# Ending a convolution by halves of the features, and summing the columns of W1 on VectorE

## The diff under test

- The convolution ends by half of the features: CONV[c] holds blocks 2c and 2c + 1, and its matmuls are 256 wide instead of 512, twice as many.
- Each half is evicted in two pieces (`add_conv`), split into its high part on ScalarE (`x_hi`) and into its low part on GpSimd (`x_lo_part`; before, VectorE did it). x with the convolution's bias is written to a place of its own.
- TensorE takes chunk 0 of the first products of three units, the mean of the statistics, chunk 0 of the fourth, the variance, and then chunk 1 of all four (`g1_of_conv`). Before, two whole units came first, with the statistics between the matmuls of the second.
- `add_w1`, `column_sums` and the filler matmuls (`stay_busy_beside`) are gone. W1 of passes 8 and 10 is loaded a second time, transposed (`w1t`, 1 MB each), and VectorE sums it in 4 pieces of 128 x 512 each, at the places of `COL_AT`. The first load is put behind weight chunk (4, 2), the second behind chunk (8, 3), where it waits for the first four sums.
- At the start of L3 the mean comes behind the second unit and the variance behind the third. Some low parts of weights move to other units (`LO_AT`).
- The low part of channel pair 2 for the convolution (`conv_lo(OWN - 1)`) moves behind the own pair's last eviction and sums, and its mean and variance come two places of the convolution earlier.

```diff
 LO_AT = {(L0[-1], 3): [(8, 2)], (L2[0], 0): [(9, 1)], (L2[0], 1): [(9, 2)], (L2[0], 2): [(9, 3)], (L2[0], 3): [(10, 0)],
-         (L2[1], 0): [(10, 1)], (L3[0], 0): [(11, 0), (11, 1)], (L3[0], 1): [(11, 2)], (L3[0], 2): [(11, 3)]}
+         (L2[1], 0): [(10, 1)], (L2[1], 3): [(10, 2)], (L3[0], 0): [(11, 0)], (L3[0], 1): [(11, 1)],
+         (L3[0], 2): [(11, 2)], (L3[0], 3): [(11, 3)]}
...
+COL_PIECES = 4
+COL_AT = [(5, 0), (5, 2), (7, 0), (7, 2), (8, 3), (9, 0), (9, 1), (9, 2)]
+W1T_AFTER = [CHUNKS * 4 + 2, CHUNKS * 8 + 3]
...
-                before, k = divmod(q - RAW, CHUNKS)
-                if before in UNSCALED and k < 2:
-                    sp.wait_ge(w1_added, 2 * UNSCALED.index(before) + k + 1)
...
+            def load_w1_rows(i):
+
+                wait(sp, col_done, COL_PIECES * i)
+                sp.dma_start(W1T[:], w1t[i]).then_inc(w1t_in, 16)
...
+                if q in W1T_AFTER:
+                    load_w1_rows(W1T_AFTER.index(q))
...
+            def x_lo_part(E, c):
+
+                if c == 0:
+                    pool.wait_ge(xhi_part, 2)
+                else:
+                    pool.wait_ge(xhi, E + 1)
+                    pool.wait_ge(xlo_part, 2)
+                for own, parity in halves(E):
+                    ins = nc.gpsimd.tensor_tensor(Xl[own, E % 2, c], P1[own, OWN, 2 * c + parity, 1:N + 1],
+                                                  Xh[own, E % 2, c].bitcast(F32), ALU.subtract)
+                    ins.then_inc(xlo if c == 1 and parity == 1 else xlo_part, 1)
...
-            add_w1(L2[0])
             pad(C - 1)
             rstd(JOB_OWN)
+            for c in range(DC):
+                x_lo_part(L2[0], c)
+            pool.wait_ge(xlo, L2[0] + 1)
             rstd(JOB_CONV)
...
-                    for own, parity in halves(E):
-                        act.wait_ge(x2_done, parity + 1)
-                        nc.scalar.activation(Xh[own, E % 2], blocks_of(P1[:, OWN], parity)[own, :, 1:N + 1], ACT.Copy
-                                             ).then_inc(xhi_half if parity == 0 else xhi, 1)
+                    for c in range(DC):
+                        for own, parity in halves(E):
+                            act.wait_ge(x2_done, 2 * c + parity + 1)
+                            nc.scalar.activation(Xh[own, E % 2, c], P1[own, OWN, 2 * c + parity, 1:N + 1], ACT.Copy
+                                                 ).then_inc(xhi if c == 1 and parity == 1 else xhi_part, 1)
                     return
...
+            def column_sum(i, piece):
+
+                dve.wait_ge(w1t_in, 16 * (i + 1))
+                at = slice(HT // COL_PIECES * piece, HT // COL_PIECES * (piece + 1))
+                nc.vector.tensor_reduce(colsum[:, i, at], W1T[:, at], AX.X, ALU.add).then_inc(col_done, 1)
...
-            def add_conv(parity):
-                dve.wait_ge(conv_mm, parity + 1)
-                dve.wait_ge(own_bias, 4 + parity)
-                at = blocks_of(P1[:, OWN], parity)[:, :, 1:N + 1]
-                nc.vector.scalar_tensor_tensor(at, CONV[parity][:].rearrange("p (c n) -> p c n", c=DC),
-                                               own_mean[:, parity:parity + 1], at, ALU.mult, ALU.add
-                                               ).then_inc(x2_done, 1)
-
-            def sums_of_conv(parity):
-                dve.wait_ge(x2_done, parity + 1)
-                sums(OF_CONV, parity, blocks_of(P1[:, OWN], parity)[:, :, 1:N + 1])
+            def add_conv(c):
+                dve.wait_ge(conv_mm, c + 1)
+                for parity in range(2):
+                    dve.wait_ge(own_bias, 4 + 2 * c + parity)
+                    nc.vector.scalar_tensor_tensor(P1[:, OWN, 2 * c + parity, 1:N + 1],
+                                                   CONV[c][:, N * parity:N * (parity + 1)],
+                                                   own_mean[:, parity:parity + 1], with_bias(c)[:, parity], ALU.mult,
+                                                   ALU.add).then_inc(x2_done, 1)
+
+            def sums_of_conv(c):
+                dve.wait_ge(x2_done, 2 * (c + 1))
+                sums(OF_CONV, c, blocks_at(P1[:, OWN], c)[:, :, 1:N + 1])
...
+                    conv_lo(OWN - 1, 0)
                     deviate(JOB_OWN)
+                    conv_lo(OWN - 1, 1)
+                    add_eps(JOB_OWN)
                     w_lo(L2[0], 3)
-                    add_eps(JOB_OWN)
                     row_scales()
                     bias_of_means()
-                    for parity in range(2):
-                        conv_lo(OWN, parity)
-                        edges_lo(parity)
-                    add_conv(0)
-                    sums_of_conv(0)
-                    add_conv(1)
-                    x_lo(E)
-                    sums_of_conv(1)
+                    for c in range(DC):
+                        conv_lo(OWN, c)
+                        edges_lo(c)
+                    for c in range(DC):
+                        add_conv(c)
+                        sums_of_conv(c)
...
-                    w_lo(E, 2)
...
+                if (E, j) in COL_AT:
+                    column_sum(*divmod(COL_AT.index((E, j)), COL_PIECES))
...
+            def g1_of_conv(c, units_of, products=range(3)):
+
+                E, par = L2[0], L2[0] % 2
+                for k in products:
+                    w, xx = ((W1h, Xh), (W1l, Xh), (W1h, Xl))[k]
+                    for j in units_of:
+                        if c == 0 and k == 0 and j >= 2:
+                            pe.wait_ge(x2_done, 2 * (j - 1))
+                        if c == 0 and k == 0 and j % 2 == 0:
+                            wait_high(pe, chunk_no(E, j // 2))
+                        if c == 0 and k == 1 and j % 2 == 0:
+                            wait_low(pe, chunk_no(E, j // 2))
+                        if c == 0 and j == 0 and k != 1:
+                            pe.wait_ge(*((xhi_part, 2) if k == 0 else (xlo_part, 2)))
+                        if c == 1 and j == 0 and k != 1:
+                            pe.wait_ge(*((xhi, E + 1) if k == 0 else (xlo, E + 1)))
+                        for i in range(TPU):
+                            col = slice((TPU * j + i) * PART, (TPU * j + i + 1) * PART)
+                            ins = nc.tensor.matmul(FIRST[j][:, N * i:N * (i + 1)], w[:, par, c, col], xx[:, par, c],
+                                                   start=c == 0 and k == 0 and i == 0,
+                                                   stop=c == 1 and k == 2 and i == TPU - 1)
+                        if c == 1 and k == 2:
+                            ins.then_inc(g1_done, 1)
+
...
+            def conv(g, part, c):
 
                 if part == 0:
-                    pe.wait_ge(chi, 2 * g + parity + 1)
+                    pe.wait_ge(chi, 2 * g + c + 1)
                 else:
-                    pe.wait_ge(clo, 2 * g + parity + 1)
+                    pe.wait_ge(clo, 2 * g + c + 1)
                 for kh in range(KS):
-                    nc.tensor.matmul(CONV[parity][:], BAND[:, parity, g, kh],
-                                     blocks_of(CV[:, g, part], parity)[:, :, kh:kh + N],
-                                     start=g == 0 and part == 0 and kh == 0, stop=False)
-
-            def conv_edges(parity):
-                for blk in range(parity, BLKS, 2):
-                    c = blk // 2
+                    for parity in range(2):
+                        nc.tensor.matmul(CONV[c][:, N * parity:N * (parity + 1)], BAND[:, parity, g, kh],
+                                         CV[:, g, part, 2 * c + parity, kh:kh + N],
+                                         start=g == 0 and part == 0 and kh == 0 and parity == 0, stop=False)
...
+                        if (g, part, c) == (1, 0, 0):
                             mean_over_partitions(JOB_OWN)
-                        if (g, part, parity) == (2, 0, 0):
+                        if (g, part, c) == (1, 1, 0):
                             variance_over_partitions(JOB_OWN)
...
             for E, J in ((L2[0], JOB_CONV), (L3[0], JOB_L2)):
                 if E in L2:
-                    for t in range(0, HT, 2):
-                        column_sums(E, range(t, t + 2))
-                        stay_busy_beside(E)
-                g1(unit(E, 0))
-                g1(unit(E, 1), statistics_of=J)
-                for u in range(unit(E, 2), unit(E + 2, 0)):
-                    g1(u)
+                    g1_of_conv(0, range(UPE - 1))
+                    mean_over_partitions(J)
+                    g1_of_conv(0, range(UPE - 1, UPE))
+                    variance_over_partitions(J)
+                    for j in range(UPE):
+                        g1_of_conv(1, range(j, j + 1))
+                else:
+                    g1(unit(E, 0))
+                    g1(unit(E, 1))
+                    mean_over_partitions(J)
+                    g1(unit(E, 2))
+                    variance_over_partitions(J)
+                    g1(unit(E, 3))
```

(143 more changed lines are left out.)

1 line of the change is left out of this document (removed).

## The computation

```python
# x: (2, 8, 256, 256), float32
x = x + L0(gn(x))      # per channel e: gelu(x[:, e] @ w1[e] + b1[e]) @ w2[e] + b2[e], H = 1024, D = 256
x = x + L1(gn(x))      # 3x3 convolution over all 8 channels, weights sign(w) * mean(|w|), edges repeated
x = x + L2(gn(x))      # as L0, with its own weights
x = x + L3(gn(x))      # as L0, with the exact gelu
# gn: GroupNorm with 4 groups of 2 channels: mean and variance over a pair of channels, and all of 256 x 256
```

## Where the time went without the edit

| what | value |
|---|---|
| time, median of 3 | 181.03 us (180.88 to 196.06) |
| profiled execution: time, span of the slowest core | 179.45 us, 177.7 us |
| spans of the 8 cores | 175.0 to 177.7 us |
| TensorE busy | 171.2 us, 96% of the span |
| VectorE busy | 142.7 us, 80% |
| ScalarE busy | 128.8 us, 72% |
| GpSimd busy | 79.9 us, 45% |
| HBM read | 29.27 MB, 168 GB/s over the span |

### Its profile

One profiled execution on the slowest core, in us unless ns is written; L12 is line 12 of the kernel. 1 busy time (PEld: TensorE's weight loads), 2 busy tenths in 40 slices (PEclk: granted clock), 3 DMA queues, 4 the chain that ended last, 5 costly groups with the idle time before them and its releaser, 6 DMA issues.

```text
span 177.7 us, 3502 instructions; the slowest of 8 cores (175.0 to 177.7 us)
## 1 busy us (share of the span) xinstructions
PE 171.2 (96%) x1308; PEld 166.6 (94%) x1308; DVE 142.7 (80%) x228; ACT 128.8 (72%) x222; POOL 79.9 (45%) x79
## 2 busy tenths in 40 slices
PE   7589999999999999999999999999999999999994
PEld 7489999999999999999999998779999999999993
DVE  0376989969999999899999997786189985689541
ACT  3179969799789889799887894451079979199630
POOL 3079915996059971299430900100069400298000
PEclk9957999999999999999999999996599999999999
DMA  6899999999725995553746554300008660300011
GB/s 140 245 301 368 243 315 333 347 252 346 249 93 130 327 233 212 168 194 118 231 148 206 160 210 121 124 2 0 0 8 238 221 235 13 117 3 4 0 59 59
DMA packets 9793, 30.09 MB, mean 169 GB/s; under 512 B 1632, under 2 KB 2544, under 8 KB 9776
## 3 DMA queue, kind: packets, MB, share of 16 engines
q1 hardware_dynamic: 9776, 29.86, 53.7%
HBM read 29.27 MB, written 0.52 MB: 168 GB/s over the span
## 4 chain that ended last, share of the span: by engine, by line
PE 75%; issue 10%; POOL 8%; DMA 4%; DVE 1%; SPq 0%; ACT 0%; DVEq 0%; POOLq 0%
PE ACC L976 30%; PE G L948 18%; PE CONV L948 15%; PE CONV L991 7%; DMA RAWW<-w 4%; POOL W1C L409 3%; POOL P L440 2%; PE STAT L976 2%; POOL Xl L399 1%; PE ACC L896 1%; PE WARM L917 1%; PE CONV L999 1%; POOL XN L389 1%; POOL RS L364 1%; DVE XN L634 1%
## 5 line engine op out<-in xcount | busy, mean ns | idle before, releaser
L364 POOL TENSOR_TENSOR RS<-VE,half 128x1 f32<-128x1 f32 (+1 forms) x8 | 7.1, 884 | 66.2 <-DVE VE L623 66.2
L679 DVE TENSOR_TENSOR W1l<-RAWW,W1h 128x1024 fp32r<-128x1024 f32 x23 | 33.3, 1450 | 1.9 <-ACT W1h L462 1.4
L679 DVE TENSOR_TENSOR W2l<-RAWW,W2h 128x1024 fp32r<-128x1024 f32 x23 | 29.2, 1270 | 2.0 <-ACT W2h L462 1.9
L976 PE MATMUL ACC<-Hl,W2h 128*128 128x256 f32 x184 | 30.3, 283 | 0.0
L976 PE MATMUL ACC<-Hh,W2h 128*128 128x256 f32 x184 | 30.1, 282 | 0.0
L976 PE MATMUL ACC<-Hh,W2l 128*128 128x256 f32 x184 | 30.0, 282 | 0.0
L462 ACT ACTIVATE W2h<-RAWW 128x1024 fp32r<-128x1024 f32 x23 | 24.1, 1056 | 2.5 <-DMA RAWW<-w 2.5
L976 PEld LDWEIGHTS ACC<-Hl,W2h 128*128 128x128 f32 x184 | 25.4, 188 | 0.3 <-DVE Hl L683 0.2
L976 PEld LDWEIGHTS ACC<-Hh,W2l 128*128 128x128 f32 x184 | 25.4, 188 | 0.0
L976 PEld LDWEIGHTS ACC<-Hh,W2h 128*128 128x128 f32 x184 | 25.4, 188 | 0.0
L462 ACT ACTIVATE W1h<-RAWW 128x1024 fp32r<-128x1024 f32 x23 | 24.1, 1057 | 0.3 <-DMA RAWW<-w 0.2
(11 more groups left out here) (99 smaller groups left out, 327.3 us busy)
## 6 DMA issues: line engine op xcount, KB each, us to landing
RAWW<-w SPq DMA_DIRECT2D x47, 512.0 KB, 4.9
XT<-x SPq DMA_DIRECT2D x3, 512.0 KB, 10.8
P<-cw_band SPq DMA_DIRECT2D x3, 512.0 KB, 10.0
XT<-x SPq DMA_DIRECT2D x2, 256.0 KB, 3.3
RAWW<-w SPq DMA_DIRECT2D x2, 256.0 KB, 6.5
XT<-cw_edge SPq DMA_DIRECT2D x1, 288.0 KB, 4.0
out<-XT SPq DMA_DIRECT2D x1, 256.0 KB, 2.0
out<-XT SPq DMA_DIRECT2D x2, 128.0 KB, 1.7
```

The costliest lines, as they stand in the source:

```text
L364: nc.gpsimd.tensor_tensor(RS[:, s], VE[:, s], half[:, s], ALU.pow).then_inc(rs_done, 1)
L679: nc.vector.tensor_tensor(dst, src, high.bitcast(F32), ALU.subtract).then_inc(wlo, 1)
L976: ins = nc.tensor.matmul(product_of(E, m), w[:, par, TPU * j + i, m * PART:(m + 1) * PART], high[:, u % RING, N * i:N * (i + 1)], start=j ...
```

## On the chip

Change in run time: +3.0%.

The changed kernel takes 186.09 us (median of 5, 185.62 to 188.41), against 180.88 us before on the same chip: a ratio of 1.030, 95% interval 1.027 to 1.033. It is slower by 3%. The profiled execution took 185.62 us. Some executions of every kernel here were disturbed; the ratios leave them out, and so do the single times of the experiments.

A forecast was written before the change was run, and what follows sets the result against it. The prediction took TensorE, busy for 96% of the span, to bound the kernel. It summed 181.0 - 5.0 (gained after the convolution) + 0.4 (further VectorE delay) = 176.4 us, range 174.5 to 179.3.

The forecast's parts named there:

- The W1 load of 1 MB (about 3 us) goes ahead of three weight chunks: On the load queue: 1 MB of W1, about 3 us, precedes three weight chunks; named as counting against the gain.
- The clock stays full between the halves: At the convolution's end: 24 products of 0.12 us follow without a gap, at full clock, while the first half is evicted.
- The first second product of L2 comes some 6 us after the convolution's end, 5.0 us sooner in all: After the convolution, over at about 120.2 us: first second product ends at about 128.2 instead of 133.1 us, 5.0 us gained.
- VectorE's column sums cost 0.9 us: Late first stage, VectorE without slack: four sums of about 0.65 us; 0.5 us delay already included, 0.4 us more added.
- The last stages gain nothing: Last stage: no gain; about 1.9 us of column sums leave TensorE, but it waits for the low part, 5.9 us later.
- The strongest way to the other side: VectorE's added 5 us and 2 MB loads delay by some 4 us, clock drop costs 3 us: 183 us; slower 0.05.

## Review

### Why the prediction was wrong

The forecast was 176.4 us, faster by 2.5%; the kernel took 186.09 us, slower by 3.0%. The step that failed is the second 1 MB load of W1, which the forecast saw go ahead of weights on the queue and left out of its sum.

**The main cause.** The second 1 MB load of the transposed W1 waits on SyncE's queue until VectorE has done its fourth column sum, at 106 us, and holds back four weight chunks of 0.5 MB and the edge rows of the convolution, among them those of the core's own pair of channels. They then come in a burst at 260 to 290 GB/s, behind that 1 MB. ScalarE splits three of the chunks, in order, ahead of the own pair's high part, which the convolution needs last, and idled 6.6 us for the first; TensorE idled 3.6 us for the high part on the slowest core, and then worked at a granted clock of 0.50 (1.2 GHz) until about 133 us. With that load alone moved behind the edge rows the kernel took 177.6 and 176.9 us, 0.985 of the time before instead of 1.030: the held load cost some 8 us. Each half of the cause alone does little to the convolution: with the hold kept and the 1 MB moved away the kernel took 177.9 and 178.5 us, and TensorE waited 0.75 us at most; with the 1 MB in place but issued 6 us earlier the convolution took 14.0 to 14.1 us, as with the load moved.

On the order of the queue, the Trainium skill says in "DMA: Bandwidth & Descriptors", section "Queues, rings and completion order", that on each of the DMA engines a ring's descriptors are consumed in ring order. By that, the trace agrees: on the slowest core W1 was issued at 105.98 us and the chunks at 106.35 us and later, W1 landed at 113.00 us and the four chunks at 114.40, 117.36, 118.94 and 120.80 us, in the order of their issue.

**Step by step.**

- *"The W1 load of 1 MB (about 3 us) goes ahead of three weight chunks."* This was seen and then left out of the sum: the convolution was taken to end at about 120.2 us, as if the loads had slack. It is the step that failed. What was missed is that the load carries a wait, so the queue stands still, and that ScalarE's order puts three chunks ahead of the convolution's last operand. Measured: 14.9 to 21.7 us for the convolution instead of 13.9, and its end at 121.8 to 129.6 us.
- *The clock stays full between the halves.* In itself right: with the wait gone every core has a clock of 1.00 there. With it, five of the six cores that waited 2.5 to 3.7 us fell to 0.50, and the two that waited 0.5 and 0.6 us did not. Filler products in the wait, with the weights about as late, brought the ratio to the time before from 1.030 down to 1.011 (1.000 to 1.021), so some 3.4 us of the loss were the clock. The trace has the like: from the own pair's first product to the first second product of L2 the slowest core took 16.9 us, and core 6, which waited 2.9 us and kept its clock, 12.1. "TensorE: Matmul & The Clock Gate" of the Trainium skill, section "What's actually happening", says that the gate is set by how busy TensorE has been recently; by that, the trace agrees on the slowest core (1.10 us busy of 4 around the fall at 119.1 us), while core 6 kept its clock through a longer wait than the one after which core 1 lost it.
- *The first second product of L2 comes some 6 us after the convolution's end, 5.0 us sooner in all.* The new length was right (6.1 forecast, 6.5 measured on all cores once the wait was gone). The old one was read from one core: the profiled slowest took 12.0 us there, with its clock at 0.50 for 6.8 us; three of the others, at 0.50 for 3.4 us, took 10.6, and four, at 1.00 throughout, took 9.1. So the gain per core is 2.6 to 5.5 us, and 5.0 us was near the upper end. How much of it the halves brought and how much the missing column sums was not tried.
- *VectorE's column sums cost 0.9 us.* Undersized, if they are what made L0 longer, which no run tried by itself: L0 went from a mean of 96.6 us over the cores to 98.0 with the load moved away, 1.4 us. With two of the sums a pass earlier it was 99.4 to 102.2 us and the kernel took 179.3 to 181.3 us: TensorE waited 1.3 us for statistics that stood behind a sum.
- *The last stages gain nothing.* Right: from the first second product of L2 to the end of the span 46.0 us before and 46.2 after, and TensorE waits 1.5 us for ScalarE at the first second product of L3, which it now reaches earlier without the column sums.
- *The strongest way to the other side*, late loads and a fallen clock, was named with 183 us, and slower as a whole was given 5%. It is near what happened, but not by its terms: L0 was later by 1.5 us and not by 4, the chunks of weights were what came too late, and the clock fell in the wait inside the convolution and not between the halves.

Without the held load the kernel took 177.6 and 176.9 us, inside the range of 174.5 to 179.3 us around 176.4. But the kernel before took 178.7 to 180.7 us beside it, where the forecast started from 181.0: the gain was 1.5% (0.5 to 2.5%) against the 2.5% forecast. What is missing fits, though no run parts them, the longer L0, the convolution longer by 0.2 us and the stretch that was read from one core.

### What to carry to other kernels

When a change adds a transfer to a queue that other transfers use, ask what it waits for before asking how large it is: a wait on an in-order queue delays everything behind it, and the engine that consumes those transfers in order passes the delay on. Put a load that waits, or that is needed late, behind those that are needed soon. And read a stretch on all cores before taking its length from the profiled one: the slowest core may be slow there for a reason, such as its clock, that most others do not share.

### What was not expected of the hardware

- How sharply the outcome parts the cores of one execution. The wait of TensorE for the own pair's high part was 0.6 us on core 0 and 3.6 us on core 2, the spans 174.8 and 183.8 us. The held load of W1 was issued 1.8 to 2.0 us before the first product of the convolution on all eight cores, so the issue doesn't part them; the landing does. The third chunk landed 9.9 us after W1's issue on cores 0 and 7 and 11.9 to 13.2 us after it on the others, and on every core TensorE's wait is this time less 9.3 to 9.5 us. Core 0 moved 414 GB/s from 108 to 112 us and core 2 259. Why the one had more bandwidth was not tried.
- An idle wait of 2.9 us did not always cost the clock: core 6 had it and kept 1.00, while core 1 with 2.5 us fell. No run tells why.
- GpSimd's subtraction on 64 x 256 elements took 0.63 to 0.72 us (1.43 us for two in a row), where 1.05 us had been estimated from the 128 x 512 one.
